# The quantised rows' scratch tensor in DRAM: every stored piece at a multiple of 64 bytes

## The edit

The rows of `xq_s` become 2112 columns long instead of 2050, and the first data column stands at 32 instead of 1. With 2 bytes per column a row is 4224 B instead of 4100 B, and a stored piece (512 B) begins at a multiple of 64 B from the tensor's start. The zero columns move along (31 and 2080), and the tile loads of 514 columns (1028 B) begin 2 B before such a multiple. The transfers, their order and their sizes are the same.

```diff
+    XQ0 = 32
-    t_xqs = nc.dram_tensor("xq_s", [nseq, 128, 8, SP2], BF16, kind="Internal").ap()
+    t_xqs = nc.dram_tensor("xq_s", [nseq, 128, 8, S + 2 * XQ0], BF16, kind="Internal").ap()
@@ load_ahead (first tile of the second block)
-                               in_=t_xqs[0, :, :, 0:514]).then_inc(xt_loaded[0], 16)
+                               in_=t_xqs[0, :, :, XQ0 - 1:XQ0 + 513]).then_inc(xt_loaded[0], 16)
@@ spill_xq
-                sync.dma_start(out=t_xqs[s, :, :, 1 + v * 256:1 + (v + 1) * 256],
+                sync.dma_start(out=t_xqs[s, :, :, XQ0 + v * 256:XQ0 + (v + 1) * 256],
@@ pads
-                    for col in (0, S + 1):
+                    for col in (XQ0 - 1, XQ0 + S):
@@ load_tile
-                    in_=t_xqs[s, :, :, t * 512:t * 512 + 514]).then_inc(xt_loaded[b], 16)
+                    in_=t_xqs[s, :, :, XQ0 - 1 + t * 512:XQ0 + 513 + t * 512]).then_inc(xt_loaded[b], 16)
```

## What the kernel has to compute

```python
x = x + attn(layernorm(x), Q_w, K_w, V_w, O_w)            # 16 heads of 64, causal
x = x + ffn(layernorm(x), w1, conv_w, conv_b, w2)

def ffn(x, w1, conv_w, conv_b, w2):
    h = bit_linear(x, w1)                  # rows quantised to 8 bits, weights to -1, 0, 1
    h = silu(depthwise_conv1d(h, conv_w, conv_b))   # 3 taps along the sequence
    return bit_linear(h, w2)
def bit_linear(x, w):
    return einsum(act_quant(x), weight_quant(w))    # scale per row; one scale per weight matrix
```

## Where the time went without the edit

| | |
|---|---|
| time, median of 3 runs | 2440.83 us (2436.87 to 2518.08) |
| profiled execution: time | 2440.86 us |
| profiled execution: span of the slowest core | 2439.3 us |
| spans of the 8 cores | 2405.5 to 2439.3 us |
| busy: TensorE, VectorE, ScalarE, GpSimd | 88%, 52%, 37%, 35% |
| bytes moved by the core's DMA | 165.31 MB, mean 68 GB/s |

### Profiler output for the unedited kernel

One profiled execution on the slowest core, in us unless ns is written; L12 is line 12 of the kernel. 1 busy time (PEld: TensorE's weight loads), 2 busy tenths in 40 slices (PEclk: granted clock), 3 DMA queues, 4 the chain that ended last, 5 costly groups with the idle time before them and its releaser, 6 DMA issues. The chain is left out here.

```text
span 2439.3 us, 46031 instructions; the slowest of 8 cores (2405.5 to 2439.3 us)
## 1 busy us (share of the span) xinstructions
PE 2139.3 (88%) x16194; PEld 1217.4 (50%) x16194; DVE 1272.2 (52%) x2270; ACT 908.9 (37%) x1066; POOL 849.4 (35%) x1185
## 2 busy tenths in 40 slices
PE   4998796997888889897628789999999999999998
PEld 1444353453444445443316556666666666666643
DVE  2327374584473626054346765565737464665753
ACT  1445465775634557786604421111111111111110
POOL 3311101110111211243705445564637454554610
PEclk9999898998999999997769999999999999999999
DMA  8414547457344524239555410101000100100001
GB/s 169 84 36 92 103 106 81 137 116 127 101 87 31 78 16 84 5 95 123 137 43 161 130 40 27 48 27 49 25 24 27 48 27 27 48 27 27 27 26 44
DMA packets 94820, 165.31 MB, mean 68 GB/s; under 512 B 17544, under 2 KB 42248, under 8 KB 94600
## 3 DMA queue, kind: packets, MB, share of 16 engines
q1 hardware_dynamic: 90520, 153.87, 29.8%
q0 software_dynamic: 2304, 8.39, 2.2%
q10 hardware_dynamic: 1776, 0.09, 0.0%
HBM read 137.14 MB, written 33.58 MB: 70 GB/s over the span
## 5 line engine op out<-in xcount | busy, mean ns | idle before, releaser
L911 ACT ACTIVATE a_pt<-a_lp,a_cb 128x1024 bf16<-128x1024 f32 (+3 forms) x640 | 614.2, 986 | 403.1 <-PE a_lp L739 225.2
L1516 POOL TENSOR_SCALAR f_dg<-c_idb,h_c 128x128 bf16<-128x128 bf16 x768 | 564.1, 749 | 524.7 <-PE f_hp L1426 473.8
L1467 PE MATMUL f_op<-f_w2q,f_hq 128*128 128x512 fp8e4 x2048 | 490.9, 382 | 19.0 <-DVE f_hq L1613 9.8
L1414 PE MATMUL f_hp<-h_x,h_w 128*128 128x257 bf16 x1920 | 449.1, 275 | 33.7 <-PEq L612 26.2
L1497 ACT ACTIVATE f_h<-f_hp,h_c 128x512 bf16<-128x512 f32 x240 | 164.9, 687 | 823.5 <-PE f_hp L1426 823.5
L1416 PE MATMUL f_hp<-h_x,h_w 128*128 128x257 bf16 x1920 | 450.3, 277 | 0.0
L1545 DVE TENSOR_TENSOR f_h<-f_hp,h_c 128x514 bf16<-128x514 f32 x240 | 166.0, 692 | 379.5 <-PE f_hp L1416 379.5
L1467 PEld LDWEIGHTS f_op<-f_w2q,f_hq 128*128 128x128 bf16 x2048 | 198.7, 98 | 272.4 <-issue 46.0
L782 PE MATMUL a_fp<-h_c,h_w 128*128 128x512 bf16 x1024 | 271.0, 389 | 40.7 <-DVE a_tt L1117 15.1
L757 PEld LDWEIGHTS a_av<-a_v,a_pt 128*128 128x128 bf16 x4352 | 210.3, 100 | 179.8 <-issue 105.2
L757 PE MATMUL a_av<-a_v,a_pt 128*128 128x65 bf16 x4352 | 249.0, 198 | 46.2 <-issue 23.7
(11 more groups left out here) (123 smaller groups left out, 1912.9 us busy)
## 6 DMA issues: line engine op xcount, KB each, us to landing
a_ws<-w SPq DMA_DIRECT2D x192, 256.0 KB
a_xf<-x SPq DMA_DIRECT2D x64, 512.0 KB, 4.5
f_wst<-w SPq DMA_DIRECT2D x32, 512.0 KB, 4.4
out<-f_ob SPq DMA_DIRECT2D x32, 512.0 KB, 3.0
h_x<-xq_s SPq DMA_DIRECT2D x8, 1028.0 KB, 7.5
x_s<-a_x SPq DMA_DIRECT2D x32, 256.0 KB, 2.3
xq_s<-a_xt SPq DMA_DIRECT2D x16, 512.0 KB
f_x<-x_s SPq DMA_DIRECT2D x32, 256.0 KB, 3.5
```

Source lines behind the costliest of these rows:

```text
L911: act.activation(ptil[:, (st % 4) * 1024:(st % 4 + 1) * 1024].rearrange("p (h q) -> p h q", h=2)[:, :, o:512], Lps[:, (st % 2) * 1024:(st ...
L1414: pe.matmul(bank[:, po:po + 257], wsl, xqt[:, xo + fc * 514:xo + fc * 514 + 257], start=(fc == 0), stop=(fc == 7))
L1467: h = pe.matmul(ops[:, bank * 512:(bank + 1) * 512], hq[:, hc * 512 + v * 128:hc * 512 + (v + 1) * 128], w2q[:, hc * 1024 + oh * 512:hc * ...
L1516: h = gp.tensor_scalar(dgb[:, (C % 3) * 384 + j * 128:(C % 3) * 384 + (j + 1) * 128], ident_bf[:, :], cw_t[:, j * 32 + hc:j * 32 + hc + 1] ...
```

## Timing with the edit

Faster: a run takes 1.5% less time than it did.

The changed kernel takes 2398.39 us (median of 4 runs, 2394.65 to 2407.5). Beside the kernel before on the same chip the ratio is 0.985, with an interval of 0.981 to 0.989: about 1.5% faster. On another chip, where the kernel before took 2413 us (median) and not 2441, the same pair gave 0.9923 (0.9893 to 0.9954). So the change is a gain on both, of 19 to 37 us, and under 2%.

What follows compares the result with a forecast made beforehand. The prediction took the kernel, where the change acts, to be bound by a transfer, the store of quantised rows. It summed 2441 - 20 (boundary) - 20 (stores in the middle) to about 2400 us, range 2368 to 2428.

Steps and rivals of the forecast that it cites:

- The first block ends with a store that is waited for, and a shorter store shortens the time.: End of the attention block: it ends when the last quantised-row store lands; SyncE waits 24.1 us, TensorE idles 26.2 us.
- Odd starts, not bytes and not the short pieces, make the store take 24 us; aligned it takes 4 us and the boundary gives back 20 us.: Block boundary, every core: pieces at odd places slow the writes; aligned, each of sixteen stores lands in about 4 us, saving about 20.
- Of 134 us that VectorE and GpSimd wait for weights behind stores, 20 come back to the end.: Stores mid-block: weight loads stand behind them; of 87.8 us VectorE and 45.8 us GpSimd waits, 20 us counted as gain.
- Loads and bytes are unchanged and cost nothing.: Transfers: nothing is added, the same number of transfers and bytes, with W1's loads hidden behind compute.
- Against it: rows exactly 4224 B apart make stores slower.: Rows meet in the same memory parts: stores twice as long, boundary plus 24 us, about 2466 us; slower by over 2%: 0.04.
- the first term: Block boundary: about 20 us leaves the end's path on every core because aligned stores land sooner.
- the second: Stores in the middle of the block: 20 us of the 134 us of waits for weights counted as gain.

## Afterwards

### Why the time came out as predicted, and which step was wrong

**The main cause.** The kernel got faster because a store whose 512 B pieces begin at odd places (not at multiples of 32 B) takes longer to land. Take the stores of quantised rows that have no other small store ahead of them. With the start shifted by 2 B at the new row pitch they landed in 9.2 us at the median, with it shifted by 32 B in 3.9, and with the change as made in 4.1 on one chip and 4.0 on another. The times follow: shifted by 2 B the kernel took 1.0001 of the time before, so the new pitch is worth nothing; shifted by 32 B it took 0.989, and the change as made (64 B) 0.985 on one chip and 0.992 on another.

The greater part of SyncE's wait for the last store, which ends the first block, has another cause, and the change leaves it in place: the store of 512 row scales in pieces of 4 B, issued ahead of every second of these stores. With it replaced by four pieces of 512 B, that wait was 5 us in the old layout and 3 in the new (with it, 24 and 17), and the kernels took 2316.2 and 2312.4 us. The odd start does not need the 4 B pieces to be dear: without them its stores still landed in 7.6 us at the median against 4.0. But little of that reached the end any more, 4 us between the profiled executions, with intervals that overlap. Why less of it counts there was not isolated. One sign is that less waiting hangs on it: the waits of VectorE and GpSimd for weight pieces, at the median core, differ by 11 us there, and by 26 and 21 between the kernels before and after on the two chips.

**How the store itself changed.** Windows over a store of quantised rows (512 KB) that has no scale store of its own core shortly ahead of it, and over the last one, which has. The last three columns are TensorE's granted clock, the DMA engines' busy share and GB/s of all the core's transfers; at the first of the two stores these include 256 KB of residual rows, issued just ahead. Before, core 0:

```profile
1240.00:1243.00 3.00, 0.00 (x0) 0.00 (x0) 2.85 (x7) 0.00 (x0) 0.74 (x2) 0.50 0.97 177
1243.00:1246.00 3.00, 0.60 (x7) 0.63 (x8) 2.48 (x10) 0.00 (x0) 0.00 (x0) 0.50 1.24 62
1246.00:1249.00 3.00, 0.41 (x4) 0.15 (x2) 0.45 (x1) 0.00 (x0) 0.00 (x0) 0.50 0.28 26
...
1257.00:1261.00 4.00, 0.00 (x0) 0.00 (x0) 0.00 (x1) 0.00 (x0) 0.00 (x0) 0.50 1.98 63
1261.00:1265.00 4.00, 0.00 (x0) 0.00 (x0) 0.00 (x0) 0.00 (x0) 0.00 (x0) 0.50 1.51 6
1265.00:1269.00 4.00, 0.00 (x0) 0.00 (x0) 0.00 (x0) 0.00 (x0) 0.00 (x0) 0.50 0.77 4
1269.00:1273.00 4.00, 0.00 (x0) 0.00 (x0) 0.00 (x0) 0.00 (x0) 0.00 (x0) 0.50 0.41 7
1273.00:1277.00 4.00, 0.00 (x0) 0.00 (x0) 0.00 (x0) 0.00 (x0) 0.00 (x0) 0.50 0.83 37
1277.00:1281.00 4.00, 0.00 (x0) 0.00 (x0) 0.00 (x0) 0.00 (x0) 0.00 (x0) 0.50 0.21 14
```

After, core 1:

```profile
1205.70:1208.70 3.00, 0.00 (x0) 0.00 (x0) 2.85 (x7) 0.00 (x0) 0.74 (x2) 0.50 0.88 265
1208.70:1211.70 3.00, 0.65 (x7) 0.68 (x8) 2.47 (x10) 0.00 (x0) 0.00 (x0) 0.50 0.00 0
...
1220.00:1224.00 4.00, 0.00 (x0) 0.00 (x0) 0.12 (x1) 0.00 (x0) 0.00 (x0) 0.50 1.31 65
1224.00:1228.00 4.00, 0.00 (x0) 0.00 (x0) 0.00 (x0) 0.00 (x0) 0.00 (x0) 0.50 2.02 8
1228.00:1232.00 4.00, 0.00 (x0) 0.00 (x0) 0.00 (x0) 0.00 (x0) 0.00 (x0) 0.50 1.30 5
1232.00:1236.00 4.00, 0.00 (x0) 0.00 (x0) 0.00 (x0) 0.00 (x0) 0.00 (x0) 0.50 0.48 6
```

With the scale stores made short, the old layout, core 1:

```profile
1138.20:1141.20 3.00, 0.00 (x0) 0.00 (x0) 2.85 (x8) 0.00 (x0) 0.74 (x2) 0.74 0.88 256
1141.20:1144.20 3.00, 0.59 (x6) 0.62 (x7) 2.47 (x10) 0.00 (x0) 0.00 (x0) 0.50 0.09 9
```

The store by itself: aligned, it is through in 3 us. With odd starts it took 8 us before, at about 60 GB/s after the first two microseconds; and hardly over 3 us in the last window, once no scale store was left in the program. The store of that window is one of the quickest with odd starts, and it would mislead to read from it that an odd start alone costs next to nothing: in the same run others took up to 13.5 us. Over the whole block, odd stores with no scale store of their own core ahead landed in 9.2 us at the median with scale stores in the program (new pitch, start shifted by 2 B), and the same stores in 8.7 with none (old layout, same chip). So most of the price is the odd start's own. Scale stores of other cores may add to it at the end of the block, where this store took 4 to 8 us over the eight cores before and under 4 without them, but that is not shown: each core's time counts from its own first instruction, and no view puts the cores on one clock. Why the price falls from some 11 us early in the block to 5 at its end stays open.

The last store: both kernels have 12 us at 4 to 8 GB/s. The 4 B pieces cause it, since the wait is gone without them, but they are not what moves in these 12 us: all of them have begun within 3 us of their issue, and what the record shows in the slow stretch (1223 to 1235 us) are 129 pieces of 512 B, the store's own; before, from 1261 to 1273 us, 131. Alignment does not remove that. The old layout then needs another 8 us for what is left of its own pieces, at 37 and 14 GB/s.

**The steps of the prediction.**

- *The first block ends with a store that is waited for, and a shorter store shortens the time.* Right: the second block took 1157 us before and 1158 after, and all the gain is in the first.
- *Odd starts, not bytes and not the short pieces, make the store take 24 us; aligned it takes 4 us and the boundary gives back 20 us.* Wrong by a factor of three. The boundary gave 7 us in the slowest cores' traces (24.1 to 17.2), 5.6 for the median core (24.0 to 18.4), and 5.3 on another chip. The step overlooked the store of row scales, issued 2 us earlier: with that store made short the last wait is 5 us in the old layout and 3 in the new. The 4 us for an aligned store were right for the stores that have no scale store ahead (4.1 us at the median); the eight of each core that have one landed in 20 us at the median.
- *Of 134 us that VectorE and GpSimd wait for weights behind stores, 20 come back to the end.* The kind was right, and the size a guess that the runs put on both sides. On the slowest cores these waits fell by 54 us, to 79, and the last store was issued 36.9 us sooner. At the median core the waits fell by 26 us and the store was issued 26 us sooner; on the other chip it moved by only 7 us.
- *Loads and bytes are unchanged and cost nothing.* Right: a tile load landed in 7.7 us against 7.5, and the second block lasted 1158 us against 1157.
- *Against it: rows exactly 4224 B apart make stores slower.* It did not happen; at that pitch an aligned store with nothing small ahead landed in 4.1 us.

The sum, 2441 - 20 - 20, about 2400 us, met the measured 2398 by luck: on the slowest cores the first term was 13 us too large and the second some 17 too small. On the chip on which the gain was 0.8%, 19 us, the forecast gain of 40 was twice the measured one.

On short pieces, the Trainium skill, "DMA: Bandwidth & Descriptors", section "Specifications", says that transfers under 512 B fall below line rate because the engine reads, modifies and writes. The runs agree on the effect: behind 2 KB of scales in 4 B pieces the queue ran at 4 to 8 GB/s for some 12 us, and with four pieces of 512 B in their place the last wait was 3 us. That reading, modifying and writing is the reason, no run shows. The same page of the Trainium skill, section "How a descriptor splits into AXI transactions", gives a beat of 32 B; that a start at a multiple of 32 B did as well here as one of 64 B (0.989 against 0.985 and 0.992) fits that grain. That section speaks of what is read, and no start at a multiple of 256 B was run, so the reason for the grain stays open.

### What to carry to other kernels

When a store waits long, look at what was issued to the same queue just ahead of it before blaming its own shape: 2 KB stores in 4 B pieces, eight on each core, cost this kernel some 80 us, the odd start of 8 MB of stored pieces on each core 19 to 37. And look at every store of a kind, not at one: those at the end of the block here hid most of the price of an odd start. Lay scratch tensors out so that stored pieces begin at multiples of 32 B; it costs a few columns of padding. A time that matches a forecast does not show that its terms did: compare each wait that was to shrink with the trace after.

### What the runs showed of the hardware

- A 512 KB store in 512 B pieces with no 4 B store ahead of it in its queue landed in 3.9 to 4.1 us at the median when the pieces began at multiples of 32 or 64 B, and in 8.8 to 9.5 when they did not. With no 4 B stores in the program at all the two were 4.0 and 7.6 on the slowest cores. With 512 pieces of 4 B issued just ahead, the medians were 17.7 to 19.6 us aligned and 21.5 to 25.5 with odd starts.
- Eight stores per core of 2 KB in 4 B pieces cost 3.4% of the kernel's time (0.9664 with them made short), about 80 us. What crawls is the store behind them: its 512 B pieces ran at 4 to 8 GB/s for 12 us, after the 4 B pieces had all begun.
- Tile loads in 1028 B pieces landed in 7.5 us where seven of eight began off a multiple of 32 B and in 7.7 where all did (6.2 to 9.9 over all cores and runs). Loads with every start aligned were not run.
